# Reordered score fills, and row maxima sent per half of the queries, in a fused attention and mixture-of-experts kernel

**Trace summary.** The page is one execution under the profiler, slowest core; times in us unless marked ns, Lnnn a source line. Parts: engine busy times, 40 slices in busy tenths (PEclk is TensorE's granted clock), DMA queues, the critical chain, the costliest instruction groups (busy, mean ns, idle before and its releaser), DMA issues.

```text
span 974.2 us, 24194 instructions
## 1 busy us (share of the span) xinstructions
PE 886.2 (91%) x9354; PEld 453.7 (47%) x9355; DVE 818.1 (84%) x1609; ACT 659.1 (68%) x988; POOL 327.7 (34%) x346
## 2 busy tenths in 40 slices
PE   3879699979989999999999999998999999999996
PEld 2664333333424343433424333348999993434343
DVE  7989989988999999999999999996665658999333
ACT  6740057767777777778777777775555558888984
POOL 4760000100000344433367750003444443666300
PEclk9785579999999999999999999999999999999999
DMA  8699610843035440404123040321222218301011
GB/s 201 216 291 326 108 17 4 254 7 60 6 59 172 86 91 29 92 29 82 51 36 55 12 63 5 60 18 59 62 65 65 65 53 204 84 3 47 4 45 44
DMA packets 73379, 78.62 MB, mean 81 GB/s; under 512 B 19825, under 2 KB 52646, under 8 KB 73046
## 3 DMA queue, kind: packets, MB, share of 16 engines
q1 hardware_dynamic: 64472, 59.41, 27.1%
q0 software_dynamic: 8464, 17.58, 6.1%
q10 hardware_dynamic: 346, 0.28, 0.1%
HBM read 44.60 MB, written 32.65 MB: 79 GB/s over the span
## 4 chain that ended last, share of the span: by engine, by line
PE 56%; DVE 35%; issue 5%; DMA 2%; ACT 2%; SPq 0%; POOL 0%; DVEq 0%; ACTq 0%
DVE half_max L1096 26%; PE ps L1413 20%; PE ps L1345 13%; PE ps L1506 7%; PE ps L1515 6%; DVE xn L940 2%; PE ps L1354 2%; PE ps L1392 2%; PE ps L1367 2%; ACT work L849 1%; DVE half_max L1106 1%; DVE stats L926 1%; PE ps L1320 1%; DMA max_dram<-max_parts 1%; PE ps L1499 1%
## 5 line engine op out<-in xcount | busy, mean ns | idle before, releaser
L1096 DVE TENSOR_REDUCE half_max<-ps 128x1 f32<-128x512 f32 x948 | 592.0, 683 | 39.3 <-PE ps L1354 21.3
L849 ACT ACTIVATE work<-ps 128x1024 f32<-128x1024 f32 x512 | 495.9, 1021 | 151.6 <-PE ps L1376 88.9
L1345 PE MATMUL ps<-kf,qf 60*128 60x512 bf16 (+4 forms) x1392 | 258.1, 313 | 33.4 <-DVE half_max L1096 21.3
L1413 PE MATMUL ps<-work,vg 128*32 128x512 f32 x2048 | 274.6, 608 | 0.8 <-ACT work L849 0.8
L1345 PEld LDWEIGHTS ps<-kf,qf 60*128 60x128 bf16 x1392 | 71.0, 93 | 297.3 <-DVE half_max L1096 270.0
L1367 PE MATMUL ps<-qf,kf 63*128 63x512 bf16 (+4 forms) x1536 | 175.1, 307 | 5.2 <-DMA qf<-max_dram 3.3
L691 POOL TENSOR_TENSOR attn<-out_cols,recip 128x128 f32<-128x128 f32 x31 | 12.9, 417 | 395.8 <-DVE recip L1124 395.7
L900 ACT ACTIVATE work<-ps,bias_cols 128x128 f32<-128x128 f32 x284 | 81.2, 368 | 64.2 <-PE ps L1506 64.2
L720 POOL DMA_INDIRECT token_y<-slot_out,slot_homes x71 | 68.3, 962 | 98.9 <-DVE slot_out L1230 96.2
L1376 PE MATMUL ps<-ahead_sb,diag 64*128 64x64 f16 x1536 | 80.5, 190 | 0.0
L1506 PE MATMUL ps<-work 128*128 128x128 f32 x568 | 76.5, 278 | 1.7 <-DVE work L1215 1.7
(11 more groups left out here) (158 smaller groups left out, 712.8 us busy)
## 6 DMA issues: line engine op xcount, KB each, us to landing
qf<-q_dram SPq DMA_DIRECT2D x64, 192.0 KB
kf<-k_dram SPq DMA_DIRECT2D x32, 192.0 KB
slot_x<-picked POOLq DMA_DIRECT2D x1, 4608.0 KB, 18.3
slot_in<-slot_x SPq DMA_DIRECT2D x71, 64.0 KB, 1.7
xn<-in_L_attn_x SPq DMA_DIRECT2D x8, 512.0 KB, 5.0
vg<-v_dram SPq DMA_DIRECT2D x16, 236.0 KB, 7.4
v_dram<-work POOLq DMA_DIRECT2D x3, 944.0 KB, 8.6
w_sb<-in_L_ffn_w SPq DMA_DIRECT2D x1, 2048.0 KB, 9.5
```

The source lines that it names most:

```text
L849: nc.scalar.activation(probs[:, at % SLOTS, 2 * pair:2 * pair + 2, :].rearrange("p h q -> p (h q)"), ps[:, 2 * pair:2 * pair + 2, :].rearr ...
L1096: reduce(half_max[:, hg % 2, qt * GH + h, half:half + 1], ps[:, bank, :], AX.X, ALU.max).then_inc(s_free, 1)
L1345: m = mm(bank[:, a - first:z - first], qf[rows, hg, pair, BEFORE if past else AFTER, qt * P:(qt + 1) * P], kf[rows, hg, pair, a:z], start= ...
L1413: i = mm(ps[32 * h:32 * h + 32, O_BANK, :], vg[:, hg, col:col + 32], probs[:, at % SLOTS, h, :], start=kt == 0, stop=kt == KT - 1)
```

**Starting point.**

- time, median of 3 runs: 979.12 us (978.02 to 981.88)
- the profiled execution's own time: 976.06 us
- its span in the profile: 974.2 us
- mean granted TensorE clock: 0.957
- TensorE matmul busy: 886.2 us (91%)
- VectorE busy: 818.1 us (84%)
- ScalarE busy: 659.1 us (68%)
- reductions of fills in the steps (L1096): 948, 592.0 us busy
- value matmuls (L1413): 2048, 274.6 us busy
- exponentials (L849): 512, 495.9 us busy

**Computes.**

```python
xn = _layernorm(x)
scores = einsum('bqhd,bkhd->bhqk', q, k) / sqrt(8) - slope[h] * abs(kpos - qpos)
s = einsum('bhqk,bkhd->bqhd', softmax(scores), v).reshape(B, L, D) @ Wout + bout
cw = ...                    # weights of the top 2 of 8 experts per token
h = gelu(einsum('bld,edh->eblh', layernorm_ffn(xn), w1) + b1)
g = silu(einsum('ble,ebld->bld', cw, einsum('eblh,ehd->ebld', h, w2) + b2) + xn)
out = x + s * g
```

**Change tried.** The first pass runs 15 steps ahead in place of 24, so 30 units of two fills stand in front in place of 48. Maxima are turned, split and transferred for each half of the queries (two per group, each half the size), at steps 2 and 10 of a group in place of step 9, and each is needed at the next multiple of eight steps. Within a step the order of the four fills of a pair of heads changes: the diagonal ones come first and last. The turn of the outputs, the spread of the maxima and the ranks go in front of the fills, which then stand one ahead of the values and three behind. SyncE's order is adapted, with one reload of x between maxima in place of two, and so is the order on ScalarE and VectorE. `max_dram`, `row_max`, `neg_max` and `max_parts` take the half's shape, which is left out below with smaller lines of the same kind.

```diff
         UNITS = KT * GH
-        AHEAD_STEPS = GSTEPS + 8
+        HALF_UNITS = UNITS // 2
+        AHEAD_STEPS = GSTEPS - 1
         AHEAD_UNITS = 2 * AHEAD_STEPS
-        FIRST_SPREAD = UNITS + 1
+        FIRST_SPREAD = HALF_UNITS + 1
...
         FILLS_0 = 2 * AHEAD_UNITS + 1 + 4
-        BATCH_FILLS = HG * (2 * UNITS + 1 + 2)
+        BATCH_FILLS = HG * (2 * UNITS + 2 + 2)
         MOE_AT = B - 1
-        MAXIMA_AT = 9
+        MAXIMA_AT = 2
         def wide_bank(k):
...
         def maxima_at(step, last):
-            return step % GSTEPS == MAXIMA_AT and not (last and step // GSTEPS == HG - 1)
+            return step % KT == MAXIMA_AT and not (last and step >= FREE_AT + MAXIMA_AT)
         def output_at(step, first):
...
         def row_max_at(step, last):
-            return step % GSTEPS == 2 * GSTEPS - AHEAD_STEPS - 1 and not (last and step // GSTEPS == HG - 1)
+            return step % KT == 0 and not (last and step >= FREE_AT)
         FREE_AT = STEPS - AHEAD_STEPS
...
             for c in range(2):
-                PROJECT_AT[FREE_AT + 8 + 4 * b + c] = ("turn", b, c)
-                PROJECT_AT[FREE_AT + 10 + 4 * b + c] = ("multiply", b, c)
-        PROJECT_AT[STEPS - 4] = ("turn", B - 1, 0)
-        PROJECT_AT[STEPS - 3] = ("multiply", B - 1, 0)
+                PROJECT_AT[FREE_AT + 4 * b + c] = ("turn", b, c)
+                PROJECT_AT[FREE_AT + 2 + 4 * b + c] = ("multiply", b, c)
+        PROJECT_AT[STEPS - 3] = ("turn", B - 1, 0)
+        PROJECT_AT[STEPS - 2] = ("multiply", B - 1, 0)
         def gate_at(step, last):
...
             at = n % STEPS
-            pair = pair_at(at, last)
-            fills = [("score0", "D"), ("score1", "D")] if pair else []
+            fills = []
             if output_at(at, first):
                 fills.append(("output", "A"))
             if ranks_at(at, routing) is not None:
                 fills.append(("rank", "D"))
-            if pair:
-                fills += [("score2", "D"), ("score3", "D")]
             if maxima_at(at, last):
                 fills.append(("maxima", "A"))
+            assert len(fills) < 2
+            if pair_at(at, last):
+                fills += [(f"score{i}", "D") for i in range(4)]
             return fills + [((what, seq, c), "D") for what, seq, c in project_at(at, last)]
+        def order_of(qt):
+            marked = 0 if qt < KT // 2 else 1
+            return (marked, 1), (1 - marked, 0), (1 - marked, 1), (marked, 0)
         def plan_of(ns, start, before, last, routing):
...
             load_values(0, 2)
-            def load_maxima(hg, group):
-                sp.wait_ge(parts_ready, group + 1)
-                sp.dma_start(max_dram[hg % 2].rearrange("r h (t q) -> (h t) r q", q=P), max_parts[:]).then_inc(max_out, 16)
-                sp.wait_ge(max_out, 16 * group + 16)
+            def load_maxima(m):
+                hg, cols = m // 2 % HG, slice(m % 2 * HALF, (m % 2 + 1) * HALF)
+                sp.wait_ge(parts_ready, m + 1)
+                sp.dma_start(max_dram[hg % 2, m % 2].rearrange("r h (t q) -> (h t) r q", q=P), max_parts[:]).then_inc(max_out, 16)
+                sp.wait_ge(max_out, 16 * m + 16)
                 for half in range(2):
                     row = 64 * half + MAX_ROW
                     for v in (AFTER, BEFORE):
-                        sp.dma_start(qf[row:row + 3, hg, :, v],
-                                     max_dram[hg % 2].rearrange("r (s e) q -> e r s q", e=2)[half]).then_inc(max_in[hg], 16)
+                        sp.dma_start(qf[row:row + 3, hg, :, v, cols],
+                                     max_dram[hg % 2, m % 2].rearrange("r (s e) q -> e r s q", e=2)[half]).then_inc(max_in[hg], 16)
             def load_again(b):
...
                         load_values(b + (hg + 3) // HG, (hg + 3) % HG)
+                    m = 2 * (b * HG + hg) + 1
+                    load_maxima(m)
+                    if last and hg in (1, 2):
+                        load_again(2 * hg - 1)
                     if not (last and hg == HG - 1):
-                        load_maxima((hg + 1) % HG, b * HG + hg + 1)
+                        load_maxima(m + 1)
                     if last and hg < 2:
                         load_again(2 * hg)
-                        load_again(2 * hg + 1)
-            load_maxima(0, 0)
+            load_maxima(0)
             attention(0, False)
...
                                      ACT.Identity).then_inc(e_free, 1)
-            def exps(at, step):
+            def exps(at, step, pairs=range(2)):
                 act.wait_ge(p_free, step + 1)
-                for pair in range(2):
+                for pair in pairs:
                     act.wait_ge(st_ps, 2 * step + pair + 1)
...
                 owner = b + n // STEPS
-                if not (last and at == STEPS - 1):
-                    exps(at + 1, step + 1)
-                if at % KT == KT - 1:
-                    output_copy(half, step)
+                more = not (last and at == STEPS - 1)
+                if more:
+                    exps(at + 1, step + 1, (0,))
                 if (n, "output") in plan.at:
                     take_outputs(b, plan.at[n, "output"], 2 * (owner * HG + hg) + half - 1, 1 - half)
                 if (n, "maxima") in plan.at:
-                    spread_maxima(b, plan, plan.at[n, "maxima"], b * HG + hg + 1, score_bank(plan.at[n, "maxima"]))
+                    spread_maxima(b, plan, plan.at[n, "maxima"], step // KT + 1, score_bank(plan.at[n, "maxima"]))
+                if more:
+                    exps(at + 1, step + 1, (1,))
+                if at % KT == KT - 1:
+                    output_copy(half, step)
                 gate = gate_at(at, last)
...
                     reduce(half_max[:, hg % 2, qt * GH + h, :], ps[:, bank:bank + 2, :], AX.X, ALU.max).then_inc(s_free, 2)
-            def whole_max(hg):
-                halves = half_max[:, hg % 2].rearrange("p (t h) c -> p h t c", h=GH)
-                tt(row_max[:], halves[:, :, :, 0], halves[:, :, :, 1], ALU.max).then_inc(max_ready, 1)
+            def whole_max(m):
+                units = half_max[:, m // 2 % 2].rearrange("p (t h) c -> p h t c", h=GH)
+                tiles = slice(m % 2 * KT // 2, (m % 2 + 1) * KT // 2)
+                tt(row_max[:], units[:, :, tiles, 0], units[:, :, tiles, 1], ALU.max).then_inc(max_ready, 1)
             def take_last(b, plan, k, half):
...
                 pair = pair_at(at, last)
-                def score(part, h):
-                    k = plan.at[n, f"score{2 * part + h}"]
+                def score(i):
+                    k = plan.at[n, f"score{i}"]
+                    part, h = order_of(pair[1])[i]
                     score_max(pair[0], pair[1], 2 * pair[2] + h, part, b, k, score_bank(k))
-                if pair:
-                    score(0, 0)
-                    score(0, 1)
-                if output_at(at - 1, first):
-                    nth = 2 * (b * HG + (n - 1) // GSTEPS) + (n - 1) // KT % 2 - 1
-                    if (n - 1, "output") in plan.at:
-                        dve.wait_ge(e_free, act_read(b, plan, plan.at[n - 1, "output"]))
-                    else:
-                        dve.wait_ge(e_free, b * BATCH_READS[1] + plan.reads[plan.start][1])
-                    sums_reciprocal(1 - half)
                 rank = ranks_at(at, routing)
...
                 if pair:
-                    score(1, 0)
-                    score(1, 1)
+                    score(0)
+                    score(1)
+                if output_at(at - 1, first):
+                    if (n - 1, "output") in plan.at:
+                        dve.wait_ge(e_free, act_read(b, plan, plan.at[n - 1, "output"]))
+                    else:
+                        dve.wait_ge(e_free, b * BATCH_READS[1] + plan.reads[plan.start][1])
+                    sums_reciprocal(1 - half)
+                if pair:
+                    score(2)
+                    score(3)
                 for what, seq, c in project_at(at, last):
...
                 k += 2
-                if n == UNITS - 1:
-                    dve.wait_ge(s_free, 2 * UNITS)
+                if n == HALF_UNITS - 1:
+                    dve.wait_ge(s_free, 2 * HALF_UNITS)
                     whole_max(0)
...
                     wait_read(pe, b, plan, k - S_RING)
-            def score_pair(hg, qt, pair, half, b, plan, k):
-                heads = (2 * pair, 2 * pair + 1)
-                first, cut, on_diag = half * HALF, qt * P + ROW, qt // 4 == half
-                for a, z, past in segments(first, first + HALF, cut):
-                    for i, h in enumerate(heads):
-                        rows, bank = rows_of(h, MAX_ROW), ps[:, score_bank(k + i), :]
-                        if a == first:
-                            wait_bank(b, plan, k + i)
-                        m = mm(bank[:, a - first:z - first], qf[rows, hg, pair, BEFORE if past else AFTER, qt * P:(qt + 1) * P],
```

(79 more changed lines are left out.)

**Effect.** The edit cost 4.5% of the run time.

The changed kernel took 1022.92 us (median of 4 runs, 1018.74 to 1026.27) beside 978.61 us for the kernel before: a ratio of 1.0449, with a 95% interval of 1.042 to 1.0477. It is 44 us slower, outside the predicted range.

What follows compares the result with a forecast made beforehand. VectorE was taken to bound steady groups and the front. Minus 16 (front), minus 14 (order), plus 5 (fills at the end), plus 16 (last sequence) and plus 4 (early transfers) gave minus 5: 974 us, 955 to 992 in 8 cases of 10.

Steps and rivals of the forecast that it cites:

- The front gets shorter by 16 us: Stretch in front: 18 units leave it, about 1.15 us each; first step starts at about 112 in place of 128, minus 16.
- New order of fills and turns: minus 14 us: Steady groups: fills without diagonals next to the values and turns before the fills save 1 us in each of 14 groups.
- In steady groups the maxima should just arrive, with 4 us of delay early on: Second-half maxima queue behind the same group's features yet just arrive; early zeroing of expert slots slows transfers, plus 4 us.
- the way to a slower kernel that the prediction named: Maxima late in every group, 3 us in each of 13, little from the new order: about 1010 us; any slowdown over 0.5%: 0.31.
- The last sequence, where SyncE's loads hold the maxima up: plus 16 us: Last sequence: SyncE is busy with loads up to the values, so maxima wanted at step 7 come late, plus 16 us.
- Nine more steps with fills at the end: plus 5 us: End of the kernel: nine steps without fills, 2.02 us each, get them and last about 2.55, plus 5 us.

**Why the prediction was wrong.**

The main cause of the slowdown is the lead. The changed kernel sends the maxima of half a group five steps before it uses them, and that is less than their way takes (turn, split, write to DRAM, read back) as soon as other transfers are in it. With the lead raised from 15 steps to 23 alone, which leaves 13 steps for it, the kernel took 995.43 us in place of 1022.92, the 35.3 us that TensorE waited for maxima to be read back were gone, and this although its second group started 12 us later. So the short lead cost about 39 us (27 and 12) and gave about 12 back. Of the 35.3 us, 6.9 were the start's and 28.4 stood in the steps. In a quiet group the way was 9 us long: the turn at 402.5, the write issued at 405.27, the reads issued from 406.66 to 409.60, and 2 us to land. TensorE wanted them at 415.

The second cause is the split in halves. With it alone, in the old order and 23 steps ahead (24 before), the kernel took 992.78 us, 14.5 more than before; the one step of lead was not tried apart from it. The turn, the split and the row maximum come twice per group; a group lasts 43.67 us in place of 42.64 at the same VectorE time.

Point by point, with what the prediction said:

- *The front gets shorter by 16 us.* Right in kind, 12.9 us measured up to the issue of the second group's values. The expected reason held: the first maxima were written behind the features, from 96.15 to 107.28, and the first second-pass matmul came at 112.2, as forecast. But in the kernel before it came at 125.2 and not at the 128 that was subtracted from.
- *New order of fills and turns: minus 14 us, 1 us of the 2 in which VectorE is idle in each group.* This is the first step that failed. With the new order alone on the kernel before, the time was 1.0022 times that before (1.0007 to 1.0036), 2 us more. The mechanism is there, plain steps went from 2.55 to VectorE's 2.49 us, but the four steps around a turn and the spread took 11.90 us in place of 11.45 and gave that back. The idle 2 us per group were counted as if the order could reach them, without following the chain through a step with a turn.
- *The halves were given no price.* This is the second step that failed: the sum had no term for the second turn and row maximum. The runs put it at 14.5 us, the size of the gain that had been booked for the order.
- *In steady groups the maxima should just arrive, with 4 us of delay early on.* They did arrive in the second sequence, where TensorE's waits for them came to nothing between 354 and 485 us. The 4 us were about right: the three groups of the first sequence took 8.4 us longer, 3 of which are the price of the halves, and the chain runs through both transfers of maxima of the second of them. In the third sequence the maxima came late, and this is the third step that failed. There two scatters of GpSimd, 2.3 us ahead of the split, and slower transfers (3.27 us for the write, 5.51 for the last read) used up the margin. TensorE waited 2.6 and 4.4 us in two groups that took 4.5 and 7.4 us longer than 43.7, at a clock of 0.96 and 0.93. Late maxima were the way to a slower kernel that the prediction named, 3 us in each of 13 groups; they came in two of these, and cost more in each.
- *The last sequence, where SyncE's loads hold the maxima up: plus 16 us.* Right in place, mechanism and size for the wait itself, 17.5 us. The clock came on top: it fell to a mean of 0.61 in a stretch of 22 us with 4.45 us of matmul, and the value matmuls after the wait took 1.84 us in place of 1.00. Together with the fills now made at the end, the last sequence is 20 us longer than with the lead of 23 steps.
- *Nine more steps with fills at the end: plus 5 us.* Right. The stretch from the last fill to the end shrank by 18.3 us, from 65.7 to 47.4 (last fill matmuls from 908.52 and from 974.07), and the nine steps that now have fills take an estimated 24.6 us (2.73 each, a sixteenth of a group), so plus 6.

So the sum missed three terms: 16 us for an order that gave nothing (minus 14 booked, plus 2 measured), 14.5 for the halves, and 12 for late maxima in the third sequence with their clock. They make 42 of the 49 us between the forecast and the measured time; the rest is about what the terms that were right in kind were off by, 3 us at the start and 1 or 2 in each of the others.

The order of SyncE's queue, which looks like the culprit in the last sequence, is only half of it. With the maxima put ahead of the features and of most expert results, the kernel took 1011.13 us, and 25.3 us of waits for maxima remained: 16.8 in the first sequence (6.7 at the start, 10.1 behind a write that landed with GpSimd's fill of the slot table), and 6.2 in the third, where a write with no load shortly before it took 3.99 us beside GpSimd's scatters of rows. Holding back GpSimd's scatters too brought that write to 1.41 us, and the kernel to 1008.63 us, a difference within the intervals.

The granted clock was 0.50, the lower of its two levels, in the 3 us behind the wait of 4.4 us (555 to 558), and 0.61 on average in the 22 us around the wait of 17.5. The Trainium skill ("TensorE: Matmul & The Clock Gate", section "What's actually happening") states that TensorE's default is the throttled level and that activity releases it. The trace agrees: the level fell in the stretch in which TensorE stood idle, and was 1.00 again in the 6 us from 862.

What stays open is the write of 12.15 us in the first sequence, which no run isolated, and how the slower writes and reads of the third are shared out between GpSimd's small scatter transfers and the features in the same queue. The run that held the scatters back changed their order, not their number, and while its first write was fast, a later one, issued at 517.75, took 4.96 us.

**What to carry to other kernels.**

A shorter lead saves its time once, at the start, and can cost in every round where the handover is slow: before cutting it, add up the whole way of the data (turn, split, write, issue of the reads, landing), in the busiest stretch and not in a quiet one, and compare it with the steps that are left. Splitting a handover in two doubles its fixed costs in each engine that takes part, so it needs a term of its own in the sum. Idle time on the bounding engine is not a gain in reserve: follow the chain through the irregular steps, since a faster plain step may only move the loss there.

**What the runs showed that was not expected.**

The same write of 12 KB took 1.39 us alone, 8.61 us behind expert results, features and values, and 9.86 us in the same place with a lead of 23 steps. It took 12.15 us with nothing before it in SyncE's queue, beside a GpSimd transfer of 72 KB that took 34.3 us. In the kernel before, in the changed one and in three variants of it with a lead of 15 steps the write at that place landed within 0.3 us of that transfer, which took 33.3 to 38.6 us: an order of one's own queue doesn't show all that a small transfer waits for. SyncE needs 2.9 us to issue four reads of 6 KB, a third of the 9 us that the maxima's way takes in a quiet group. And a wait costs more than its length where it lets the clock fall: a group with a wait of 4.4 us took 7.4 us longer.
